# A fused convolution, linear attention and Mamba kernel: units of four states, repeated by DMA, and a front end in other slots

## The edit

A unit is now 64 channels times four states: the 128 partitions hold 32 channels x 4 states, twice along the free axis, and 16 units (4 groups of states x 4 pairs) make a chunk. dt and u go to DRAM and come back repeated four times. B and C are spread once for each group of four states, from fp32. The sums take the states together with a matrix of 64 columns, `pick`. The states lie in a ring of four units; the PSUM tile of the mix has one buffer instead of two. The lower clamp of the softplus is a Relu on ScalarE in place of a maximum on VectorE; the residues of the bf16 parts are gone. The steps of the front end and of layer 0 stand in other slots.

```diff
-DRING = 4
-CRING = 4
-WRING = 2
+DRING = 4
+WRING = 4
+GS = 4
+GROUPS = S // GS
+PAIRS = DI // 64
-TAPS_AT = {9: (0, 5), 10: (5, 10), 11: (10, 15), 12: (15, 20), 13: (20, 25)}
+TAPS_AT = {7: (0, 5), 8: (5, 10), 9: (10, 15), 10: (15, 20), 11: (20, 25)}
...
-        b_ps = [banks[:, 0, :], banks[:, 2, :]]
-        unit_ps = [banks[:, 1::-1, :], banks[:, 1:3, :]]
-        c_ps = banks[:, 3, :]
+        unit_ps = banks[:, 0:2, :]
+        bc_ps = [banks[:, 2, :], banks[:, 3, :]]
...
+            def store_dt(f):
+                sync.wait_ge(s["dt_ready"], after(f))
+                sync.dma_start(dt_scr.rearrange("(h p) t -> p h t", h=HALVES), dt[:, :, :]).then_inc(dt_stored, 16)
+                sync.wait_ge(dt_stored, f * 16 + 32)
...
+            def pair_rows(scr, p):
+                at = scr[64 * p:64 * p + 1, :]
+                return bass.AP(at.tensor, at.offset, [[2 * CH, 32], [0, GS], [1, 2 * CH]])
+            def spread_dt(f, p):
+                sync.wait_ge(s["decay_ready"], after(f * S - PAIRS + p))
+                sync.dma_start(dt4[:, p, :, :].rearrange("c i t -> c (i t)"), pair_rows(dt_scr, p)).then_inc(dt_spread[p], 16)
...
+            def spread_b(q, g, par):
...
+                nc.tensor.matmul(bc_ps[g % 2], onehot[:, g, :], dbl[0:BC, par, :],
...
+            def sum_units(q, m):
+                g, h = m // 2, m % 2
+                pe.wait_ge(s["multiplied"], after(q * S + 2 * m + 1))
...
+                for i in range(2):
+                    for k in range(2):
+                        last = nc.tensor.matmul(y_ps[h][64 * k:64 * k + 64, :], pick[:, i, :],
+                                                weighted[:, (2 * m + k) % WRING, i, :], start=g == 0 and i == 0,
+                                                stop=g == GROUPS - 1 and i == 1)
...
+            def softplus_positive(f):
+                act.wait_ge(s["sp_sum"], after(f))
+                nc.scalar.activation(sp_c[:, :, :], sp_c[:, :, :], ACT.Relu).then_inc(s["sp_pos"], 1)
...
+                for i in range(2):
+                    last = nc.scalar.activation(decay[:, n % DRING, i, :], dt4[:, p, i, :], ACT.Exp,
+                                                scale=A[:, g, 2 * p + i:2 * p + i + 1])
...
-                        if n == 3:
+                        if n == 2:
                             if ahead:
                                 silu_x(f, 1 - par, 0)
                                 silu_x(f, 1 - par, 1)
                             silu_z(q, 0)
                             silu_z(q, 1)
                             act.preload_act_table_set("natural_log_exp_and_others")
-                        if n == 4 and ahead:
-                            take_dbl(f, 1 - par)
-                        if n == 5 and ahead:
-                            second_parts(f, 1 - par)
-                        if n == 6 and ahead:
+                            if ahead:
+                                take_dbl(f, 1 - par)
+                        if n == 3 and ahead:
                             softplus_take(f, 1 - par, 0)
                             softplus_take(f, 1 - par, 1)
-                        if n == 7 and ahead:
                             softplus_exp(f)
...
+                dve.wait_ge(s["scanned"], after((q * S + n) * 2 - 1))
+                nc.vector.tensor_tensor(unit_ps, u4[:, p, :, :], bc_ps[g % 2][:, None, :].broadcast_to([128, 2, CH]),
+                                        ALU.mult).then_inc(s["mixed"], 1)
+            def scan(q, n, par):
+                dve.wait_ge(s["multiplied"], after(q * S + n - WRING))
...
+                            if n == 4:
+                                softplus_error(f)
+                            if n == 5:
+                                softplus_sum(f)
+                            if n == 7:
+                                softplus_end(f, 1 - par)
                             if n == 8:
-                                softplus_error(f)
-                            if n == 10:
-                                softplus_sum(f)
-                            if n == 12:
-                                softplus_end(f, 1 - par)
-                            if n == 13:
                                 input_rate(f, 1 - par)
```

More of the change, by code:

```diff
@@ L26 @@
 DRING = 4
-CRING = 4
-WRING = 2
+WRING = 4
+GS = 4
+GROUPS = S // GS
+PAIRS = DI // 64
+HCOLS = 2 * CH + GROUPS - 2
 BN_EPS, NORM_EPS = 1e-5, 1e-6
@@ L33 @@
 FIN_TURNS = N // (FIN_BUFS * FIN)
-BC3 = 3 * 2 * S
+BC = 2 * S
 DIL = (6, 12, 18)
@@ L100, in program, with states @@
         zeros = sb("zeros", [1, EDGE * F])
[L101 to L105, removed]
+        h_mem = sb("h_mem", [128, WRING * 2 * HCOLS])
+        h_ring = h_mem[:, :].rearrange("c (k i t) -> c k i t", k=WRING, i=2)
+        decay_mem = sb("decay_mem", [128, DRING * 2 * CH])
+        decay = decay_mem[:, :].rearrange("c (k i t) -> c k i t", k=DRING, i=2)
+        weighted = sb("weighted", [128, WRING, 2, CH])
+        spread_mem = sb("spread_mem", [128, 2 * PAIRS * 2 * CH])
+        spread = spread_mem[:, :].rearrange("c (a p i t) -> c a p i t", a=2, p=PAIRS, i=2)
+        dt4, u4 = spread[:, 0, :, :, :], spread[:, 1, :, :, :]
+        def states(par, n):
+            first = GROUPS - 1 - n // PAIRS + (CH - 1 if par else 0)
+            return h_ring[:, n % WRING, :, first:first + CH]
         y_relu = sb("y_relu", [128, CH])
@@ L139, in program @@
         mom = sb("mom", [128, 4])
-        fin_x = [h_mem[:, k * FIN:(k + 1) * FIN] for k in range(FIN_BUFS)]
-        fin_y = [h_mem[:, k * FIN:(k + 1) * FIN] for k in (FIN_BUFS, FIN_BUFS + 1)]
+        fin_x = [spread_mem[:, k * FIN:(k + 1) * FIN] for k in range(FIN_BUFS)]
+        fin_y = [h_mem[:, k * FIN:(k + 1) * FIN] for k in range(2)]
         fin_g = [decay_mem[0:F, 0:FIN], decay_mem[0:F, FIN:2 * FIN],
@@ L170, in program @@
         xr_stored, image_stored, mv_loaded = sem("xr_stored"), sem("image_stored"), sem("mv_loaded")
+        dt_stored, u_stored = sem("dt_stored"), sem("u_stored")
+        dt_kept, u_kept = sem("dt_kept"), sem("u_kept")
+        dt_spread = [sem(f"dt_spread{p}") for p in range(PAIRS)]
+        u_spread = [sem(f"u_spread{p}") for p in range(PAIRS)]
         fin_loaded = [sem(f"fin_loaded{p}") for p in range(FIN_BUFS)]
@@ L198, in _ @@
         def _(sync):
-            for x in (*feat_stored, xr_stored, image_stored, *out_stored):
+            for x in (*feat_stored, xr_stored, image_stored, dt_stored, u_stored, *dt_spread, *u_spread, *out_stored):
                 sync.sem_inc(x, 16)
@@ L264, in body @@
                     q = img * IMG_CH + local
-                    if not (last and j == BODY - 1):
-                        store_features(q + 1, (j + 1) % 2)
+                    f = q + 1
+                    ahead = not (last and j == BODY - 1)
+                    if ahead:
+                        store_features(f, (j + 1) % 2)
                     if not last:
@@ L270, in body @@
                         store_xr(q - 1)
+                    if ahead:
+                        store_dt(f)
+                        spread_dt(f, 0)
+                        store_u(f)
+                        spread_dt(f, 1)
+                        spread_dt(f, 2)
+                        spread_u(f, 0)
+                        spread_dt(f, 3)
+                        spread_u(f, 1)
                     if layer0 and not last:
                         window(img + 1, local + 2, j, q + IMG_CH + 2)
+                    if ahead:
+                        spread_u(f, 2)
+                        spread_u(f, 3)
             def section(img, layer0):
@@ L279, in section @@
                         window(img + 1, p, p, (img + 1) * IMG_CH + p)
+                f0 = img * IMG_CH
+                store_dt(f0)
+                for p in range(PAIRS):
+                    spread_dt(f0, p)
+                store_u(f0)
+                for p in range(PAIRS):
+                    spread_u(f0, p)
                 body(img, 0, layer0, first=True)
@@ L439, in sum_unit @@
                     pe.wait_ge(s["y_taken"], after(q * 2 - 1))
-                for h in range(HALVES):
-                    last = nc.tensor.matmul(y_ps[h], ident[:, :], weighted[:, n % WRING, h, :],
-                                            start=n == 0, stop=n == S - 1)
+                for i in range(2):
[3 more added lines that the diff above has]
+                                                stop=g == GROUPS - 1 and i == 1)
@@ L457, in body @@
                     for n in range(S):
[L458 to L467, removed]
+                        if n % 2 == 1 and n >= 3:
+                            sum_units(q, (n - 3) // 2)
@@ new lines, in body @@
+                        if n == 1 and prev:
+                            sum_units(q - 1, 7)
+                        g = n // 4 + 1
+                        if n % 4 == 0:
+                            if g < GROUPS:
+                                spread_c(q, g, par)
```

(113 more changed lines are left out.)

214 lines of the change are left out of this document (95 added, 119 removed).

## The program it belongs to

```python
dbl = xm @ x_proj_w.T
dtr, Bm, Cm = jnp.split(dbl, [DT_RANK, DT_RANK + D_STATE], axis=-1)
dt = jax.nn.softplus(dtr @ dt_proj_w.T + dt_proj_b)
A = -jnp.exp(A_log)
dA = jnp.exp(dt[..., None] * A)[0]
dBx = (dt[..., None] * Bm[:, :, None, :] * xm[..., None])[0]
def step(h, inp):
    dA_t, dBx_t, C_t = inp
    h = dA_t * h + dBx_t
    return (h, h @ C_t)
_, ys = jax.lax.scan(step, h0, (dA, dBx, Cm[0]))
y = ys[None] + Dp * xm
y = y * jax.nn.silu(z)
return y @ out_proj_w.T
```

## Where the time went without the edit

| what | value |
|---|---|
| time, median of 3 (lowest to highest) | 19506.54 us (19502.33 to 19507.44) |
| profiled execution: time, span of its profile | 19479.18 us, 19477.4 us |
| busy in the span: PE, DVE, ACT, POOL | 16801.6 (86%), 16553.7 (85%), 11631.1 (60%), 12745.5 (65%) us |
| 6000 to 8000 us: PE, DVE, ACT, POOL busy | 1773.12, 1777.69, 1255.04, 1391.01 us |
| 6000 to 8000 us: granted TensorE clock, DMA share | 0.93, 0.10 |
| chain that ended last: PE, DVE, issue | 57%, 16%, 15% |
| POOL weighing L1048: mean of one, busy | 2369 ns, 9688.9 us |
| ACT decay L670: mean of one, busy | 714 ns, 5403.1 us |
| DVE subtractions L891, L896 in 6000 to 8000 us: mean of one | 692 ns, 654 ns |
| DMA of a window (L225), 1792 KB: issue to landing | 7.1 us |

### Its profile

How to read it: one execution, slowest core, us unless ns; L and a number is a source line. 1 busy time by engine, 2 the same in 40 slices (tenths; PEclk the granted TensorE clock), 3 DMA queues, 4 the chain that set the end, 5 groups by cost and what they waited for, 6 DMA issues and landing times.

```text
span 19477.4 us, 209814 instructions
## 1 busy us (share of the span) xinstructions
PE 16801.6 (86%) x52352; PEld 7112.0 (37%) x52352; DVE 16553.7 (85%) x15366; ACT 11631.1 (60%) x18543; POOL 12745.5 (65%) x5892
## 2 busy tenths in 40 slices
PE   8899989999899998999899998999989998777766
PEld 5333333333333333333333333333333333222222
DVE  0799989999899998999899998999989998899964
ACT  1566656666566665666566665666656665666631
POOL 0577767777677776777677776777767776777730
PEclk8899989999899998999899998999989998899975
DMA  3100010000100001000100001000010001000025
GB/s 116 40 32 32 32 30 31 32 32 32 30 32 32 32 32 30 32 32 33 32 31 32 32 32 30 32 32 32 31 31 32 32 32 26 5 5 5 5 99 198
DMA packets 368334, 717.96 MB, mean 37 GB/s; under 512 B 82829, under 2 KB 83827, under 8 KB 350596
## 3 DMA queue, kind: packets, MB, share of 16 engines
q1 hardware_dynamic: 358852, 647.88, 10.1%
q10 hardware_dynamic: 9216, 67.11, 0.8%
HBM read 562.82 MB, written 152.12 MB: 37 GB/s over the span
## 4 chain that ended last, share of the span: by engine, by line
PE 57%; DVE 16%; issue 15%; DMA 4%; ACT 4%; POOL 4%; DVEq 1%; SPq 0%; POOLq 0%; ACTq 0%
PE banks L441 25%; PE banks L354 11%; DVE banks L910 9%; PE banks L419 4%; DVE h_mem L918 4%; PE banks L427 4%; PE banks L432 3%; POOL weighted L1048 3%; DMA windows_mem<-g_scr 3%; PE banks L448 2%; PE banks L376 2%; PE banks L349 1%; DVE yt L927 1%; PE banks L367 1%; PE banks L365 1%
## 5 line engine op out<-in xcount | busy, mean ns | idle before, releaser
L1048 POOL TENSOR_TENSOR weighted<-h_mem,c_sb 128x1024 f32<-128x1024 f32 x4096 | 9688.9, 2369 | 5013.5 <-PE banks L441 3937.9
L918 DVE TENSOR_TENSOR_SCAN h_mem<-decay_mem,h_mem,banks 128x512 f32<-128x512 f32 x8192 | 10042.1, 1268 | 145.6
L441 PE MATMUL banks<-weighted,ident 128*128 128x512 f32 x16384 | 8201.5, 624 | 203.8 <-DVE yt L927 156.6
L910 DVE TENSOR_TENSOR banks<-u,banks 128x1024 f32<-128x1024 f32 x4096 | 4979.5, 1216 | 1026.7 <-PE banks L427 977.7
L670 ACT ACTIVATE decay_mem<-dt,A 128x512 f32<-128x512 f32 x8192 | 5403.1, 714 | 58.2 <-POOL dt L1072 58.2
L677 ACT ACTIVATE c_sb<-banks 128x512 f32<-128x512 f32 x4096 | 2445.6, 597 | 4492.7 <-PE banks L432 4482.2
L441 PEld LDWEIGHTS banks<-weighted,ident 128*128 128x128 f32 x16384 | 3245.3, 200 | 3105.0 <-issue 2225.0
L427 PE MATMUL banks<-parts,onehot 96*128 96x512 bf16 x4096 | 1648.6, 403 | 1040.2 <-DVE h_mem L918 1006.7
L354 PE MATMUL banks<-windows_mem,w_taps 128*32 128x512 f32 (+3 forms) x12288 | 2314.8, 577 | 0.0
L432 PE MATMUL banks<-parts,onehot 96*128 96x512 bf16 x4096 | 1631.5, 398 | 17.7 <-ACT c_sb L677 17.7
L427 PEld LDWEIGHTS banks<-parts,onehot 96*128 96x128 bf16 x4096 | 462.6, 113 | 3186.3 <-DVE h_mem L918 2183.1
(11 more groups left out here) (121 smaller groups left out, 13023.4 us busy)
## 6 DMA issues: line engine op xcount, KB each, us to landing
windows_mem<-in_x SPq DMA_DIRECT2D x256, 1792.0 KB, 7.1
xr_scr<-xr SPq DMA_DIRECT2D x256, 256.0 KB, 2.0
h_mem<-xr_scr SPq DMA_DIRECT2D x64, 1024.0 KB
out<-h_mem ACTq DMA_DIRECT2D x64, 1024.0 KB, 9.3
g_in<-g_tok SPq DMA_DIRECT2D x256, 59.5 KB, 2.6
g_tok<-q_feat SPq DMA_DIRECT2D x8, 1088.0 KB
g_scr<-g SPq DMA_DIRECT2D x256, 34.0 KB
decay_mem<-g_scr SPq DMA_DIRECT2D x32, 136.0 KB
```

The source lines that it names most:

```text
L441: last = nc.tensor.matmul(y_ps[h], ident[:, :], weighted[:, n % WRING, h, :], start=n == 0, stop=n == S - 1)
L910: nc.vector.tensor_tensor(unit_ps[n % 2], u[:, par, :, :], b_ps[n % 2][:, None, :].broadcast_to([128, HALVES, CH]), ALU.mult) \
L918: nc.vector.tensor_tensor_scan(h[:, n, half, :], decay[:, n % DRING, half, :], unit_ps[n % 2][:, half, :], h[:, n, half, CH - 1:CH], ALU.m ...
L1048: nc.gpsimd.tensor_tensor(weighted[:, n % WRING, :, :], h[:, n, :, :], c_sb[:, n % CRING, None, :].broadcast_to([128, HALVES, CH]), ALU.mu ...
```

## A guess before measuring

VectorE was to become the bound, near 61 us; with 1 us for banks and 2 us for the front end, 64 us per chunk. Saving 1,610 us less about 80 for prologues gave 17,950 us, range 17,350 to 18,700.

## Measured

Run time went up by 3.7%.

| | before | after |
|---|---|---|
| time, median | 19504.64 us | 20222.25 us (20221.92 to 20223.56, 4 runs) |
| ratio, 95% interval | | 1.0368 [1.035, 1.0386] |
| span of the profile | 19477.4 us | 20220.1 us |
| granted TensorE clock, 460 to 16400 us | 0.93 | 0.78 |

A forecast was written before the change was run, and what follows sets the result against it.

The forecast's parts named there:

- VectorE's own work: VectorE per chunk: sixteen mixes and 32 scans, 58.7 us, plus some 3 us of gate, statistics and keys; near 61 us.
- the single pair of banks: Each mix must wait out both scans before it: some 0.06 us sixteen times, estimated at 1 us per chunk.
- the term for the late front end: Front end squeezed into ScalarE's slots 2 to 4, alternating with TensorE; decays and weighings come late, 2 us per chunk.
- the base: The 70.3 us chunk before the change, from one gate's start to the next, from which 6.3 us were saved.
- The gain on TensorE: State sums write 64 columns in alternating halves; two abreast, their 8201.5 us would halve, 16 us per chunk.
- TensorE stops setting the pace: With the sums' time halved, TensorE no longer sets the chunk's pace and VectorE becomes the bound, near 61 us.
- The wait for copies of B: VectorE's idle time before the mix, 110.9 us in 28 chunks, goes: 4 us per chunk.
- The repeats by DMA: The repeating DMAs were said to have about four slots of slack each.
- The longer starts: Eight longer prologues give back about 80 us of the 1,610 us saved.
- The rival named for the slower side: ScalarE's alternating steps hold GpSimd at softplus, VectorE waits for ring slots: 10 us per chunk, 19,700 us; slower 0.09.

## Afterwards

### Why the prediction was wrong

The forecast was 17,950 us, and 64 us a chunk: 61 us of VectorE's own work, 1 us for the single pair of banks and 2 us for a front end that comes late. Measured were 20,222 us and 71.7 us a chunk.

- **The main cause: a serial chain of ScalarE and TensorE that holds VectorE some 9 us in each chunk.** The step that failed is the term for the late front end. It was put at 2 us; VectorE waited 2070.6 us in the seven images with both layers, 219 times, 9.5 us each, for a copy of layer 0's keys that ScalarE makes only behind the chain. The chain is the front end's, from the convolution's silu to the softplus. It begins when the gate, the step with which VectorE takes a chunk's sums, has freed its buffers, and lasts 22.3 us, and VectorE has about 15 us of its own units to fill it with. The 7.5 us more than put are some 1,920 us in 256 chunks, of the 2,272 us between forecast and result. Another 256 us are the base: the 70.3 us from which the forecast subtracted is one chunk, and the mean before the change is 69.3 us.
- **Nearly half of that wait is the clock, which the forecast had left out.** It took TensorE's work to shrink at an unchanged speed. With the changed work the mean granted clock fell from 0.93 to 0.78 (which part of the work did it was not tried), and to 0.50, the lower of the two levels (1.2 GHz), in the chain, where a z projection took 2.08 us and not 1.13. The kernel before showed the lower clock too, from 6035 to 6040 us; the 1.61 us of a dt projection that the forecast quotes lie between the 1.14 us and 2.07 us that others took. With six added matmuls a chunk whose result is thrown away, and which held the full clock in the chain, ScalarE's waits in it went from 9.7 to 5.3 us (0.70 + 1.45 + 0.95 + 0.87 + 1.29) and the chain from 22.3 to 17.8 us in the chunks compared, VectorE's wait for the keys from 9.5 to 5.2 us a chunk, and the time fell by 729 us to 19,493, although the gate now waited 247.8 us for the later sums. "TensorE: Matmul & The Clock Gate" of the Trainium skill, section "What's actually happening", says that the slow state is the default and that activity lifts it; the trace agrees with two levels, 0.50 and 1.00, and the added matmuls did lift it.
- **More than a third is order on ScalarE.** With the softplus's three passes put behind the decays of unit 7 and the copies, alone, VectorE's wait was 5.8 us a chunk and the time 19,369 us, 853 less, with the z projection still at 2.08 us. With this and the held clock the wait was 2.8 us and the time 18,782 us, 3.6% under the kernel before. What the last 2.8 us rest on was not tried.
- **It is not the place of one wait.** With the keys' tile made early the time was 20,215 us; with the softplus's passes put late as well 19,820, and with one and two more moves of order 19,831 and 19,852. The wait went on from the keys to the output's copy and the decays, to the squared keys, to the copies of B. No order is shown by this to be hopeless, but VectorE's own order is not where the time lies.
- **The gain on TensorE was right in kind.** Eight instructions of the sums take 1.94 us at the full clock, where four took 1.72 us before: 1.8 abreast. "TensorEngine Tiling (Array Packing)" of the Trainium skill, section "Theoretical Speedup", gives up to 2x for 64 columns, and the trace comes near it. At the half clock the same eight take 3.68 us, which gives the gain back, so the sums' busy time fell by 28% (8201.5 to 5929.9 us) and not by half. That TensorE stops setting the pace held outside the chain and not in it.
- **VectorE's work was right in sum.** Its busy time fell to some 62 us a chunk (71.8 less 9.8 us of waiting, from the gate at 6092 us to the next; 61 + 1 forecast). The wait for copies of B, 4 us a chunk, went as forecast. The single pair of banks cost some 2 us a chunk and not 1: where nothing is waited for, a mix follows the one before it after 3.75 us, before after 3.61 us, since it starts 0.04 us behind the end of the scans and no longer 0.08 us ahead of it.
- **The repeats by DMA had the slack they were given within an image**: from 460 to 16400 us VectorE's wait for u shows 7 times only, at the start of each image (416.2 us in all), although the DMA engines' share rose from 0.10 to 0.29. The longer starts were put at 10 us each. From one image to the next it took 90.8 us more than before, of which 32 chunks of 2.4 us are 77; some 15 are left for the start.
- **The rival named for the slower side came near**: ScalarE's alternating steps late, GpSimd held at its softplus (12.7 us in one chunk), VectorE idle for 10 us a chunk, where 9.5 were measured. But it had VectorE wait for slots of the ring of states, and VectorE waited for the keys' copy; GpSimd ended only 4.2 us of its waits in these images, so that GpSimd is held is another result of the chain and not what holds VectorE. The clock was not in it, and its 19,700 us stood on the same base of 70.3 us. The chance of slower had been put at 0.09.

### What to carry to other kernels

Where a change takes work from TensorE, read the granted clock by stretches and cost what is left at the lower level too, above all the matmuls that alternate with another engine. Such a chain is added up step by step from rows, with each hand-over, and set against the work that the bound engine has until it needs the result. When moving the instruction that waits only moves the wait, look for what starts and ends the chain.

### What the runs showed of the hardware

Added work made the kernel faster: six thrown-away matmuls a chunk, 128 x 128 by 512 columns, saved 729 us, with nothing else eased than the clock. Five in other places raised the clock only until the chain had begun, made the gate wait 415.9 us for the sums, and cost 234 us. TensorE's busy share fell only from 86% to 81% while its mean clock went from 0.91 to 0.757, since an instruction at the lower clock is busy for longer (a z projection for 2.08 us and not 1.13). GpSimd's weighing of the same 128 x 1024 values took 2184 ns instead of 2369; no run looked into why.
